# A graph aggregation ahead of causal attention: normalised rows with a column of ones are aggregated, maxima products move in among the aggregation, and GpSimd inverts the softmax denominators

### What is the reference?

```python
# graph layer
f   = layernorm(x)
h   = f @ neigh_W.T
h   = adj @ h / (adj.sum(axis=1, keepdims=True) + 1.0)
x   = x + concat([f, h], -1) @ lin_W.T
# transformer block on layernorm(x)
u   = layernorm(x)
a   = rmsnorm(u, ln1_w)
q, k, v = rope(a @ wq.T), rope(a @ wk.T), a @ wv.T
att = softmax(causal(q @ k.T / sqrt(32)))
u2  = u + (att @ v) @ wo.T
flat = rmsnorm(u2, ln2_w)
weights = top2(softmax(flat @ router_w.T)), normalised
out = sum_e weights[:, e] * ((silu(flat @ w1[e].T) * (flat @ w3[e].T)) @ w2[e].T)
return x + u2 + out
```

### What was edited?

The aggregation takes the normalised rows `xn` themselves; their last channel is replaced by a column of ones, so that the product with `adj` has the degree as its last column. A normalised row sums to zero over its channels, so the missing channel is put back through differences of weights (`wnd`, `l1d`). The aggregate is evacuated by ScalarE and projected with `wx` (neighbour weights times `lin2`, and a unit column), 129 columns for each tile. The degree sums on GpSimd and VectorE go. Mean and variance come from `bn_stats` and `bn_aggr`, the normalising from ScalarE. Items of the list stand among all chunks of the aggregation from the second on: the projections of chunks 0 to 3, and 146 entries of the queue of maxima (17, 21, then 27 for each chunk). The query stacks have four buffers (QS) and the exponentials five (PB, six before). The inverse of the denominators and the product with it (`yd`) go from VectorE, where they were four reciprocals and a product, to GpSimd, as a power of -1 and a product.

```diff
-WARM_START = (6, 7)
+WARM_START = 20
...
+MT_BEHIND = 3
+MAXIMA_AT = {(3, 4): 0, (5, 1): 1, (7, 3): 2}
+Z_AT, Z_FIRST_AT = (0, 4), (24, 28)
+PROJECTED_AT, H_ROWS_AT = 2, 15
+QUOTA = {0: 14, 1: 13, 2: 40, 3: 62, 4: 87, 5: 113}
+PROJ_AT = 0.8
+SPREAD = {0: 0.9, 7: 0.9}
+FIRST_AT = {1: 4.5}
...
-POOL_GRPS = 6
-POOL_ADDS = 2 * POOL_GRPS - 1
-FOLDS = 2
-QS = 3
-PB = 6
+QS = 4
+PB = 5
...
+        queue = []
+        for c in range(NCH):
+            queue += scores(c)[:MT_BEHIND] + [("mt", c - 1)] * (c > 0) + scores(c)[MT_BEHIND:] + [("mr", c)]
+        queue.append(("mt", NCH - 1))
+
+        def take(n):
+            got, queue[0:n] = queue[0:n], []
+            return got
+
+        for c in range(4):
+            early(c + 1, (22, 24, 26, 28), project(c))
+        early(2, range(10, 28), take(17))
+        early(3, range(10, 31), take(21))
+        for ic in range(4, NCH):
+            early(ic, range(4, 31), take(27))
...
-            for ic in range(NCH):
-                for k in range(POOL_GRPS):
-                    if ic == k == 0:
-                        pool.wait_ge(s_fill, 2)
-                    pool.wait_ge(s_adj[k % RING], adj_count(ic, k))
-                    for half in range(1 if k == 0 else 2):
-                        if k:
-                            pool.wait_ge(s_adj_pool, POOL_ADDS * ic + 2 * k - 1 + half)
-                        elif ic:
-                            pool.wait_ge(s_fold, FOLDS * (ic - 1) + 1)
-                        r = ring[:, k % RING, :, :]
-                        a, b = (r[:, 0:2, :], r[:, 2:4, :]) if k == 0 else (acc_p[:, :, :], r[:, 2 * half:2 * half + 2, :])
-                        nc.gpsimd.tensor_tensor(acc_p[:, :, :], a, b, ALU.add).then_inc(s_adj_pool, 1)
...
+                if kind == "yd":
+                    pool.wait_ge(s_dv, c + 1)
+                    pool.wait_ge(s_y, c + 1)
+                    pool.wait_ge(s_one, 6)
+                    nc.gpsimd.tensor_tensor(rd[:, :], rd[:, :], minus1[:, :].broadcast_to([P, CH]), ALU.pow).then_inc(s_rd, 1)
+                    pool.wait_ge(s_rd, c + 1)
+                    nc.gpsimd.tensor_tensor(yT[:, :], od[:, :], rd[:, :], ALU.mult).then_inc(s_yd, 1)
...
+            def deviations(n, b):
+                act.wait_ge(s_var, TPC * (n + 1))
+                nc.scalar.activation(sd[:, b, 0, :], mv[:, b, :, 1], ACT.Sqrt, bias=eps5[:, 0:1]).then_inc(s_std, 1)
+                nc.scalar.activation(sd[:, b, 1, :], mv[:, b, :, 1], ACT.Sqrt, bias=eps11[:, 0:1],
+                                     scale=1.0 + 1e-6).then_inc(s_std, 1)
+
+            def normalise(c):
+
+                b = c % 2
+                act.wait_ge(s_lnr, c + 1)
+                for t in range(TPC):
+                    n = TPC * c + t
+                    nc.scalar.activation(xn[:, n, 0:C - 1], xs[:, n, 0:C - 1], ACT.Identity, bias=nb[:, b, 0, t:t + 1],
+                                         scale=rs[:, b, 0, t:t + 1]).then_inc(s_xn, 1)
+
+            def normalise_x1(ic):
+
+                b = ic % 2
+                act.wait_ge(s_lnr, NCH + ic + 1)
+                if ic:
+                    act.wait_ge(s_ht, ic)
+                for t in range(TPC):
+                    n = TPC * ic + t
+                    nc.scalar.activation(hn[:, t, :], xs[:, n, :], ACT.Identity, bias=nb[:, b, 1, t:t + 1],
+                                         scale=rs[:, b, 1, t:t + 1]).then_inc(s_hn, 1)
+                for t in range(TPC):
+                    n = TPC * ic + t
+                    nc.scalar.activation(us[:, n, :], xs[:, n, :], ACT.Identity, bias=nb[:, b, 0, t:t + 1],
+                                         scale=rs[:, b, 0, t:t + 1]).then_inc(s_u, 1)
+
+            def evacuate_aggregate(ic):
+                act.wait_ge(s_adj_pe, NGRP * (ic + 1))
+                if ic:
+                    act.wait_ge(s_nat, ic)
+                nc.scalar.copy(aggT[:, :], ps[:, 4 * (ic % 2), :]).then_inc(s_aggT, 1)
...
-            def centre(src, b):
-
-                step(nc.vector.reduce_sum(st[:, b, 0, :], src, X_AXIS))
-                step(nc.vector.tensor_scalar_mul(st[:, b, 1, :], st[:, b, 0, :], -1.0 / C))
-                nc.vector.tensor_tensor(cen[b], src, wide(st[:, b, 1, :]), ALU.add).then_inc(s_cen, 1)
-
-            def variance(n, b):
-                dve.wait_ge(s_sq, n)
-                nc.vector.reduce_sum(st[:, b, 2, :], sq[b], X_AXIS).then_inc(s_var, 1)
-
-            def inverse(n, b):
-                dve.wait_ge(s_std, n)
-                step(nc.vector.reciprocal(st[:, b, 4, :], st[:, b, 3, :]))
...
+            def statistics(tile, b):
+
+                for t in range(TPC):
+                    step(nc.vector.bn_stats(bst[:, b, t, :], xs[:, tile + t, :]))
+                settled()
+                for t in range(TPC):
+                    nc.vector.bn_aggr(mv[:, b, t, :], bst[:, b, t, :]).then_inc(s_var, 1)
+
+            def invert(n, b):
+
+                dve.wait_ge(s_std, 2 * (n + 1))
+                step(nc.vector.reciprocal(rs[:, b, :, :], sd[:, b, :, :]))
+                settled()
+                dve.wait_ge(s_var, TPC * (n + 1))
+                means = mv[:, b, :, 0].unsqueeze(1).broadcast_to([P, 2, TPC])
+                nc.vector.scalar_tensor_tensor(nb[:, b, :, :], means, -1.0, rs[:, b, :, :],
+                                               ALU.mult, ALU.mult).then_inc(s_lnr, 1)
...
-            def fold(ic):
-
-                dve.wait_ge(s_adj[6 % RING], adj_count(ic, 6))
-                if ic:
-                    dve.wait_ge(s_deg, ic)
-                r = ring[:, 6 % RING, :, :]
-                nc.vector.tensor_tensor(acc_v[:, :, :], r[:, 0:2, :], r[:, 2:4, :], ALU.add).then_inc(s_adj_dve, 1)
-                dve.wait_ge(s_adj[7 % RING], adj_count(ic, 7))
-                for half in range(2):
-                    dve.wait_ge(s_adj_dve, 3 * ic + 1 + half)
-                    nc.vector.tensor_tensor(acc_v[:, :, :], acc_v[:, :, :], ring[:, 7 % RING, 2 * half:2 * half + 2, :],
-                                            ALU.add).then_inc(s_adj_dve, 1)
-                dve.wait_ge(s_adj_dve, 3 * ic + 3)
-                dve.wait_ge(s_adj_pool, POOL_ADDS * (ic + 1))
-                nc.vector.tensor_tensor(acc_v[:, :, :], acc_v[:, :, :], acc_p[:, :, :], ALU.add).then_inc(s_fold, 1)
-                dve.wait_ge(s_fold, FOLDS * ic + 1)
-                nc.vector.tensor_tensor(acc_v[:, 0, :], acc_v[:, 0, :], acc_v[:, 1, :], ALU.add).then_inc(s_fold, 1)
...
-            def mean(ic):
-
-                if ic + 1 < NCH:
-                    dve.wait_ge(s_deg, ic + 1)
-                    nc.vector.tensor_scalar_add(deg[:, :], ps[:, 2, :], 1.0).then_inc(s_rdeg, 1)
-                    dve.wait_ge(s_rdeg, 2 * ic + 1)
-                    nc.vector.reciprocal(deg[:, :], deg[:, :]).then_inc(s_rdeg, 1)
...
+            dve.wait_ge(s_wp, 2)
+            nc.vector.tensor_copy(wx[:, 0:C], ps[:, 2, 0:C]).then_inc(s_wx, 1)
+            nc.vector.tensor_copy(l1x[:, :], ps[:, 3, 0:C]).then_inc(s_wx, 1)
+
+            def z_add(ic):
+                xc = xs[:, TPC * ic:TPC * ic + TPC, :]
+                dve.wait_ge(s_zm, ic + 1)
+                nc.vector.tensor_tensor(xc, xc, ps[:, 1, :].rearrange("p (t c) -> p t c", c=C), ALU.add).then_inc(s_z, 1)
+
+            def x1_rows_of(ic, first, projected, signal):
+
+                n = projected.shape[1]
+                dve.wait_ge(s_z, ic + 1)
+                at = dg[:, first:first + n]
+                nc.vector.tensor_scalar_add(at, projected[:, :, C], 1.0).then_inc(s_deg, 1)
+                degrees[0] += 1
+                dve.wait_ge(s_deg, degrees[0])
+                nc.vector.reciprocal(at, at).then_inc(s_deg, 1)
+                degrees[0] += 1
+                dve.wait_ge(s_deg, degrees[0])
+                for t in range(n):
+                    row = xs[:, TPC * ic + first + t, :]
+                    last = nc.vector.scalar_tensor_tensor(row, projected[:, t, 0:C], dg[:, first + t:first + t + 1], row,
+                                                          ALU.mult, ALU.add)
+                    last.then_inc(signal if signal is not s_x1 and t == n - 1 else s_x1, 1)
+                x1_done[0] += n - (signal is not s_x1)
...
-                if kind in DIVIDE[:4]:
-                    k = DIVIDE.index(kind)
-                    dve.wait_ge(s_dv, c + 1)
-                    nc.vector.reciprocal(rd[:, P * k:P * k + P], rd[:, P * k:P * k + P]).then_inc(s_rd, 1)
-                    return
                 if kind == "yd":
-                    dve.wait_ge(s_rd, 4 * c + 4)
-                    dve.wait_ge(s_y, c + 1)
-                    nc.vector.tensor_tensor(yT[:, :], od[:, :], rd[:, :], ALU.mult).then_inc(s_yd, 1)
...
-            def aggregate(ic, jg, among=()):
+            def aggregate(ic, jg):
 
                 pe.wait_ge(s_adj[jg % RING], adj_count(ic, jg))
                 if jg == 0 and ic >= 2:
                     pe.wait_ge(s_aggT, ic - 1)
```

(163 more changed lines are left out.)

309 lines of the change are left out of this document (99 added, 210 removed).

### What does the profiler show before the change?

How to read it: one execution, slowest core, us unless ns; L and a number is a source line. 1 busy time by engine, 2 the same in 40 slices (tenths; PEclk the granted TensorE clock), 3 DMA queues, 4 the chain that set the end, 5 groups by cost and what they waited for, 6 DMA issues and landing times.

```text
span 1292.4 us, 17176 instructions
## 1 busy us (share of the span) xinstructions
PE 1103.3 (85%) x5488; PEld 605.4 (47%) x5489; DVE 810.3 (63%) x1395; ACT 475.7 (37%) x1059; POOL 717.4 (56%) x540
## 2 busy tenths in 40 slices
PE   6998878979788888888889889889978896988892
PEld 4543333434344444444434344434433244888881
DVE  8666875676756774785676777677737213644444
ACT  2200000000254353534534544454556652444441
POOL 7388872786133546456456557446656952434341
PEclk8999879989788897888889889898989998999996
DMA  5676747747320201002001100300000002222116
GB/s 207 205 268 260 252 175 243 255 150 276 102 72 7 67 5 49 23 7 56 9 7 37 29 7 11 131 1 16 3 2 5 14 1 72 101 55 57 54 48 208
DMA packets 45368, 114.51 MB, mean 89 GB/s; under 512 B 8885, under 2 KB 26333, under 8 KB 36573
## 3 DMA queue, kind: packets, MB, share of 16 engines
q1 hardware_dynamic: 39789, 102.41, 24.0%
q0 software_dynamic: 4352, 9.05, 2.1%
q10 hardware_dynamic: 1152, 2.10, 0.4%
HBM read 90.79 MB, written 14.32 MB: 81 GB/s over the span
## 4 chain that ended last, share of the span: by engine, by line
PE 48%; DVE 11%; issue 4%; ACT 3%; DMA 2%; POOL 2%; SPq 1%; ACTq 0%; POOLq 0%; DVEq 0%
PE ps L1394 10%; PE ps L1437 9%; PE ps L1530 9%; PE ps L1593 6%; DVE mx L1155 5%; PE ps L1413 4%; PE ps L1612 4%; PE ps L1604 2%; ACT pb L784 2%; DVE rd L1136 1%; DMA kst<-result_rows 1%; POOL dispatched_rows L693 1%; PE ps L1470 1%; POOL pb L686 1%; SPq L553 1%
## 5 line engine op out<-in xcount | busy, mean ns | idle before, releaser
L686 POOL TENSOR_TENSOR pb<-pb 128x512 f32<-128x512 f32 (+2 forms) x280 | 324.1, 1187 | 234.1 <-PE ps L1394 233.9
L1155 DVE TENSOR_REDUCE mx<-ps 128x1 f32<-128x512 f32 (+3 forms) x576 | 337.9, 636 | 162.0 <-PE ps L1437 127.2
L784 ACT ACTIVATE pb<-ps 128x512 f32<-128x512 f32 (+2 forms) x576 | 290.5, 564 | 335.3 <-PE ps L1530 268.8
L1437 PE MATMUL ps<-kst,qst 96*128 96x512 f32 (+3 forms) x576 | 253.9, 483 | 60.0 <-DVE mx L1155 49.8
L1530 PE MATMUL ps<-qst,kst 97*128 97x512 f32 (+2 forms) x576 | 232.7, 452 | 26.6 <-ACT pb L784 18.5
L1321 PE MATMUL ps<-ring,gs 128*128 128x512 f32 x512 | 243.8, 616 | 8.7 <-DMA ring<-adj_t 5.9
L667 POOL TENSOR_TENSOR acc_p<-acc_p,ring 128x1024 f32<-128x1024 f32 x80 | 200.5, 2506 | 23.5 <-DMA ring<-adj_t 15.4
L1437 PEld LDWEIGHTS ps<-kst,qst 96*128 96x128 f32 x576 | 112.2, 206 | 206.5 <-DVE mx L1155 93.3
L1530 PEld LDWEIGHTS ps<-qst,kst 97*128 97x128 f32 x576 | 116.4, 208 | 100.5 <-ACT pb L784 67.1
L1394 PE MATMUL ps<-pb,v 128*32 128x512 f32 (+3 forms) x1152 | 158.9, 626 | 0.0
L1321 PEld LDWEIGHTS ps<-ring,gs 128*128 128x128 f32 x512 | 97.4, 197 | 109.6 <-issue 101.7
(11 more groups left out here) (192 smaller groups left out, 1242.7 us busy)
## 6 DMA issues: line engine op xcount, KB each, us to landing
ring<-adj_t SPq DMA_DIRECT2D x64, 1024.0 KB, 4.9
qst<-hl SPq DMA_DIRECT2D x96, 64.0 KB, 2.0
pb<-dispatched_rows SPq DMA_DIRECT2D x72, 66.0 KB, 1.9
kst<-result_rows SPq DMA_DIRECT2D x8, 512.0 KB, 7.7
kst<-hl SPq DMA_DIRECT2D x48, 64.0 KB, 2.0
w<-w_t SPq DMA_DIRECT2D x1, 2728.0 KB, 9.3
cs<-cos_t SPq DMA_DIRECT2D x8, 256.0 KB, 3.2
cs<-sin_t SPq DMA_DIRECT2D x8, 256.0 KB, 3.5
```

Source lines behind the costliest of these rows:

```text
L686: nc.gpsimd.tensor_tensor(pb[:, even % PB, h, lo:CH], pb[:, even % PB, h, lo:CH], pb[:, odd % PB, h, lo:CH], ALU.add).then_inc(s_add, 1)
L784: nc.scalar.activation(pb[:, sn % PB, h, lo:CH], ps[:, n % SB, lo:CH], ACT.Exp, scale=SCALE).then_inc(s_exp, 1)
L1155: nc.vector.reduce_max(mx[:, TPC * h + t, k:k + 1], bank[:, 0:w], X_AXIS).then_inc(free(o), 1)
L1437: last = nc.tensor.matmul(bank[:, 0:w], qst[0:STACK, c % QS, h, P * t:P * t + P], kst[0:STACK, h // 2, CH * k:CH * k + w], start=True, sto ...
```

### How fast was the old version?

| what | value |
|---|---|
| median of 3 runs | 1292.11 us (1291.24 to 1297.89) |
| profiled execution, its own time | 1294.25 us |
| its span | 1292.4 us |
| mean granted TensorE clock | 0.912 |
| PE busy | 1103.3 us (85%) |
| DVE busy | 810.3 us (63%) |
| POOL busy | 717.4 us (56%) |
| ACT busy | 475.7 us (37%) |
| TensorE busy between 500 and 900 us | 87.0, 88.2, 89.2 and 89.6 of each 100 us |
| products of the aggregation, first and last start | 26.9 and 334.5 us |
| transfers: fastest windows of the aggregation | 269 GB/s (80 to 100 us), 256 GB/s (200 to 250 us) |

### What was expected?

TensorE was taken to set the pace where the change acts. Savings of 10 + 8 + 15 + 12 = 45 us, less a few for new waits, gave 1250 us, range 1215 to 1283.

### Did it help?

Slower: a run takes 42.8% more time than it did.

| what | before | after |
|---|---|---|
| median, 4 runs of each | 1292.43 us | 1844.57 us (1841.17 to 1855.95) |
| ratio | | 1.428 (95% interval 1.4216 to 1.4343) |
| profiled span | 1292.4 us | 1854.1 us |
| mean granted TensorE clock | 0.912 | 0.769 |
| PE busy | 1103.3 us | 1086.9 us (59%) |

A forecast was written before the change was run, and what follows sets the result against it.

The forecast's parts named there:

- the price of the power: Inverse of the denominators on GpSimd: no row has a power there; its add of 128x512 takes 1.19 us.
- The idle time was read as slack: Inverse on GpSimd: a power of up to some 8 us each stays hidden behind GpSimd's 234 idle us.
- The way to the other side: Attention: power 20 us or more, eight times holding up pair additions, TensorE stopped some 10 us; 1310 us; slower 0.09.
- The expected gain: Whole kernel: 10 + 8 + 15 + 12 = 45 us saved, less a few for new waits.
- Start: Start of the kernel: first aggregation product near 15 us instead of 27, needing only one normalised chunk; about 10 us saved.
- Start and gaps together: Start about 10 us; aggregation's TensorE gaps should mostly close because VectorE is relieved, some 15 us.
- Products saved: TensorE: the halved z product and the missing degree products save some 8 us.
- Maxima products moved in: Aggregation: about 90 more maxima products of 0.42 us, 38 us of TensorE added; it ends later, near 350 us.
- Behind the aggregation: Attention: 38 to 43 us of TensorE taken away; fewer VectorE maxima and reciprocals give 10 to 15 us back.

### Why was the prediction wrong?

**The main cause.** The power of -1 on GpSimd takes 81.95 us for 128x512, eight times 655.6 us, and almost none of it is hidden: TensorE waited 637.2 us for the divided attention. Put alone into the kernel before, it added 643 us (1291.76 to 1934.99). With a plain product of the same shape on the same engine and in the same place, the changed kernel took 1210.53 us instead of 1844.57. The rest of the change is a gain, of 5.5% with the inverse on VectorE (1222.11 us) and of 6.3% with that product on GpSimd.

**The step that failed: the price of the power.** The forecast was 1250 us with a range of 1215 to 1283. It said that no row has a power on GpSimd, took 1.19 us for an addition as the nearest (the mean of three widths; those of 128x512 took 1.30 us), and let the power be anything up to 8 us. The power took 81.95 us, ten times that bound. The range should not have been cut so narrow: 0.91 of the chances stood on this unmeasured term being small. The arithmetic that names the danger was at hand: eight instructions, each ahead of a projection, so every 10 us of power are worth up to 80 us. The trace before cannot price the power at all, so a wide range, reaching far over 1300 us, was the honest one. The Trainium skill, "GPSIMD Engine Reference", section 4.1, sends elementwise additions, products and maxima on a tile to VectorE, with GpSimd about twice as slow for two inputs. The Trainium skill, "GPSIMD Engine Reference", section 3.1, gives 2.6 cycles per element for a two-input operation at 1.2 GHz, which is an estimate of 1.1 us for 512 columns; the product of the two tensors took 1.26 us here, near it. VectorE made the same product in 0.92 us in the kernel with the inverse there, so GpSimd took 1.4 times as long, less than the twofold stated. These figures are for such simple operations, and a power is far from them: 160 ns for each column where the product takes 2.5 ns.

**The idle time was read as slack.** The forecast held that a power of up to some 8 us stays hidden behind the 234 us in which GpSimd was idle. With the power on a quarter of the columns, the division was 22.8 us long and TensorE waited 19.3 us for it in each chunk, so about 3.5 us were hidden. By that, a power of 8 us would have made TensorE wait some 8 x (8 + 1.3 - 3.5) = 46 us, an estimate; from the 1210.53 us of the kernel with a product in its place this leads to about 1250 us. The forecast would then have been met, but by luck, since the gain of the rest was larger than forecast. GpSimd's idle time lies between pair additions that TensorE soon asks for. That shows in the run in which the projection and what follows were put 4 key steps later, with the power on a quarter of the columns: its wait for the division fell from 154.3 to 20.5 us, but TensorE then waited 120.0 us for the pair additions behind the power, and the time fell by 9 us only (1363.63 to 1354.96, one run of each).

**The way to the other side named the right instruction and mostly the wrong wait.** It had the power at 20 us or more, each holding up the pair additions and, with five buffers of exponentials, stopping TensorE for some 10 us, the last one in the open tail, and 1310 us. What stopped TensorE in the changed kernel was the output projection, which waits for the power's own result, in all eight chunks. Its waits for the projection's input, for exponentials and for pair additions (us in total, times, longest):

```profile
PE ps L1434 <- POOL yT L682: 637.2, 8, 85.3
PE ps L1482 <- ACT pb L788: 32.2, 40, 3.1
...
PE ps L1380 <- POOL pb L674: 0.8, 1, 0.8
```

With the product in the place of the power the wait for exponentials was 34.7 us, no shorter, and the power alone in the kernel before, with its six buffers, lost as much. So the five buffers carry none of the loss. The wait for the pair additions became the limit only in the run that put the projection later. The size was too small as well: a power of 20.75 us stopped TensorE for 19.3 us and gave 1363.63 us. The chance of slower, 0.09, was much too low for an unpriced instruction in front of a projection in every chunk.

**The expected gain is there, and larger than forecast.** It was put at 45 us less a few; with the inverse on VectorE it is 70 us (1291.76 to 1222.11). With the product in the place of the power the profiled span went from 1292.4 to 1208.5 us, 83.9 us: 19.7 before the last product of the aggregation starts (334.5 to 314.8) and 64.2 behind it. The windows from the start to that product, of the kernel before:

```profile
0.00:334.50 334.50, 292.07 (x816) 143.76 (x817) 241.51 (x265) 36.54 (x73) 228.69 (x94) 0.93 0.63 223
```

and of the kernel with the product (the columns are length, busy time and instructions of PE, weight loads, DVE, ACT and POOL, granted clock, DMA share, GB/s):

```profile
0.00:314.80 314.80, 301.16 (x996) 156.02 (x998) 134.53 (x379) 57.91 (x146) 32.43 (x30) 0.99 0.70 245
```

Behind it, before and with the product:

```profile
334.50:1292.40 957.90, 811.20 (x4675) 461.67 (x4673) 568.79 (x1131) 439.12 (x986) 488.71 (x446) 0.90 0.14 42
314.80:1208.50 893.70, 768.08 (x4525) 440.47 (x4523) 473.79 (x985) 433.25 (x990) 497.98 (x456) 0.90 0.14 42
```

- Start: the first product of the aggregation began at 11.9 us instead of 26.9, 15 us for the 10 forecast.
- Start and gaps together: TensorE's idle time in these windows went from 334.5 - 292.1 = 42.4 us to 314.8 - 301.2 = 13.6 us, 29 us for the 25 forecast.
- Products saved: until 340 us, z products 16.7 to 8.4 us, degree products 7.4 to none, transposes 14.0 to 9.0 us, against 8.7 us of projections with the column of degrees: 12 us for the 8 forecast.
- Maxima products moved in: records of them until the last product of the aggregation rose from 39 to 140, 101 for the 90 forecast, and 38 us were forecast for them. The aggregation was to end near 350 us (the forecast's own terms, 334.5 - 10 - 8 - 15 + 38, give 340) and ended at 315. TensorE's busy time rose by 9 us only, so with the 12 us saved the products moved in took some 21 us of it. What the forecast left out is, by an estimate, the clock: busy time times granted clock went from 292.1 x 0.93 = 272 us to 301.2 x 0.99 = 298 us; that is 26 us more work, and with the 12 us saved it is in line with the 38 us. At 0.93 the same work would have been busy for 320 us.
- Behind the aggregation: TensorE was busy for 43 us less (811.2 to 768.1), for the 38 to 43 us of maxima products forecast, and idle for 21 us less (146.7 to 125.6), for the 10 to 15 us forecast. Its waits for maxima went from 40.0 to 14.0 us, and those for exponentials rose from 18.5 to 34.7 us.

**What the clock adds to the loss.** In two of the waits for the power the granted clock was 0.54 and 0.53, near the lower of its two levels (1.2 GHz), and TensorE was busy for 1086.9 us in the slow kernel against 1069.2 us in the one with the product: 18 us, with the same number of instructions. The profiled spans agree: 1854.1 - 1208.5 = 646 us, against 630 us less waiting for the projection's input (637.2 to 6.8) and these 18. The Trainium skill, "TensorE: Matmul & The Clock Gate", Part 1, has the clock fall to the lower level when the engine idles and come back with activity; the trace agrees, with 0.53 in a wait and 0.97 between 1450 and 1536 us. That is small beside 637 us and sits in the same cause.

**What stays open.** The power was tried on GpSimd alone, so the runs do not say what it costs on another engine; nor do they tell whether its time depends on the exponent. Nor was its dependence on the values raised to the power tried. The gain of the rest, the 29 us less idle in the aggregation and the 64 us behind it, was not taken apart by runs of its own, and no run tells whether the longer waits for exponentials come from the five buffers.

### What carries over to other kernels?

An operation for which the profile has no row cannot be priced from its neighbours on the same engine: the same engine and shape gave 1.04 us for a product and 81.95 us for a power. Multiply the unknown by its count and ask for each use who waits behind it; a wide range is the honest answer, and one probe settles it. An engine's idle time is slack only as far as the next result that is asked of it, here some 3.5 us of 22.8, and moving the consumer later only turned most of the wait into one for the next instructions of the same queue.

### What did the runs show of the hardware?

- A power on GpSimd, its exponent -1 broadcast from one column: 81.95 us for 128x512 and 20.75 us for 128x128, 160 to 162 ns for each column; min and max of the eight lie within 0.03 us of each other in both.
- On the same engine a product of 128x512 with a broadcast constant takes 1.04 us and a product of two full tensors 1.26 us. VectorE's reciprocal takes 0.94 us for 128x128, 7.3 ns for each column, a twenty-second of the power's.
- With TensorE kept busy through the aggregation the granted clock was 0.99 over 315 us, where it had been 0.93, and that paid for some 18 us of added products, an estimate (301.2 x 0.06).
